# Attention and mixture-of-experts kernel: pieces of the late experts' weights split in other chunks, and the last slot's results in more buffers

## The edit

The 25 half pieces move: from seven in slot 0 and three in each of slots 1 to 6, to 3, 1, 5, 5, 6 and 5 in slots 0 to 5. The high part of a piece at chunk 1 is made one chunk earlier from slot 2 on. The parked load stands between the two halves of the turns, no longer ahead of both. In the last slot the second half of the results of the slot before it is turned back one chunk earlier, and its four results are made in chunks 4 (two), 6 and 7. The last slot's own four results use two more buffers (the tiles of the gathered rows, free by then) and their second half a second PSUM bank.

```diff
-FILL = [*range(1, FC), *(FC * s + c for s in range(1, E) for c in (1, 3, 6))]
-FILL_HI = [*range(1, FC), *(FC * s + c for s in range(1, E) for c in (0, 3, 5))]
+FILL = [FC * s + c for s, chunks in enumerate(((1, 2, 5), (3,), (1, 3, 5, 6, 7), (1, 3, 5, 6, 7), (1, 2, 3, 5, 6, 7), (1, 3, 5, 6, 7))) for c in chunks]
+FILL_HI = [k - 1 if k >= 2 * FC and k % FC == 1 else k for k in FILL]
+LAST = NTP - SUB
...
+        def turned_bank(n):
+            return turn_bank if n < 2 * NS - 1 else bank[0]
...
+        def result_tile(c):
+            return xg[c % 2].bitcast(F32) if LAST <= c < LAST + 2 else y_sb[c % 2]
...
             for s in range(NS - 1):
-                if s == E - 2:
-                    park_in()
                 for half in range(2):
+                    if s == E - 2 and half == 1:
+                        park_in()
                     for i in range(2):
                         turn_tile(s + 1, 2 * half + i)
                     for j in range(NU, len(LATE)):
...
                 pool.indirect_dma_start(out=out, out_offset=bass.IndirectOffsetOnAxis(ap=slot_tok[:, c:c + 1].bitcast(U32), axis=0),
-                                        in_=y_sb[c % 2], in_offset=None, compute_op=ALU.add).then_inc(y_out[c % 2], 16)
+                                        in_=result_tile(c), in_offset=None, compute_op=ALU.add).then_inc(y_out[c % 2], 16)
...
             def result(c):
                 dve.wait_ge(yt_mm, c // 2 + 1)
-                if c >= 2:
+                if LAST <= c < LAST + 2:
+                    dve.wait_ge(xg_turned[c % 2], 32 * (NS - 1))
+                elif c >= LAST + 2:
+                    dve.wait_ge(y_out[c % 2], 16 * (c // 2 - 1))
+                elif c >= 2:
                     dve.wait_ge(y_out[c % 2], 16 * (c // 2))
-                nc.vector.tensor_scalar(y_sb[c % 2], turn_bank[:, c % 2 * D:(c % 2 + 1) * D], slot_w[:, c:c + 1], None, ALU.mult).then_inc(y_ready, 1)
+                turned = turned_bank(c // 2)[:, c % 2 * D:(c % 2 + 1) * D]
+                nc.vector.tensor_scalar(result_tile(c), turned, slot_w[:, c:c + 1], None, ALU.mult).then_inc(y_ready, 1)
...
-                    if c in (4, 5, 7) and s > 0:
+                    if c in (4, 5, 7) and 0 < s < NS - 1:
                         result(SUB * (s - 1) + (4, 5, 7).index(c))
                     if c == 0 and s > 1:
                         result(SUB * (s - 1) - 1)
-                    if k in FILL[0:len(LATE) - NU]:
+                    if s == NS - 1 and c in (4, 6, 7):
+                        result(SUB * (s - 1) + (4, 0, 6, 7).index(c))
+                    if s == NS - 1 and c == 4:
+                        result(SUB * (s - 1) + 1)
+                    if k in FILL:
                         late_lo_part(NU + FILL.index(k))
             hidden_lo(FC * NS - 1)
             yT_copy(NS - 1)
-            for c in range(SUB * (NS - 1) - 1, NTP):
+            for c in range(LAST, NTP):
                 result(c)
...
-                if 2 * s + half > 0:
+                if 0 < 2 * s + half < 2 * NS - 1:
                     pe.wait_ge(y_ready, 2 * (2 * s + half))
...
-                    if c in (3, 6) and s > 0:
-                        turned_result(s - 1, c // 6)
+                    if c == 3 and s > 0:
+                        turned_result(s - 1, 0)
+                    if c == (6 if s < NS - 1 else 5) and s > 0:
+                        turned_result(s - 1, 1)
```

More of the change, by code:

```diff
@@ L853, in _ @@
                         yT_copy(s - 1, c - 1)
-                    if k in FILL_HI[0:len(LATE) - NU]:
+                    if k in FILL_HI:
                         late_hi_part(NU + FILL_HI.index(k))
@@ L1424, in turned_result @@
                     for kc in range(KC):
-                        ins = nc.tensor.transpose(turn_bank[:, i * D + kc * P:i * D + (kc + 1) * P], yT[:, kc, r:r + P], identf[:, :])
+                        ins = nc.tensor.transpose(turned_bank(2 * s + half)[:, i * D + kc * P:i * D + (kc + 1) * P], yT[:, kc, r:r + P], identf[:, :])
                 ins.then_inc(yt_mm, 1)
```

## The computation

```python
x = x + cross_attention(layernorm(x), ctx)        # 16 heads, difference of two softmaxes
h = layernorm(x).reshape(2048, 256)
probs = softmax(h @ gate_w.T)
w, idx = top_k(probs, 2); w = w / w.sum(-1)
combine[token, idx] += w                          # 2048 x 8
for e in range(8):
    g, u = split(h @ gate_up[e].T)                # 1024 each
    acc += combine[:, e:e+1] * (silu(g) * u @ down[e].T)
x = x + acc
```

## The kernel as it stood

| what | value |
|---|---|
| time, three runs | 588.61 us median (584.62 to 589.33) |
| profiled execution, own time / span | 581.16 / 579.2 us |
| TensorE matmul busy | 503.0 us (87% of the span) |
| VectorE / ScalarE / GpSimd busy | 388.4 / 347.2 / 272.6 us |
| TensorE busy in 358.0 to 376.6 (a long slot) | 18.60 us of 18.60 |
| TensorE busy in 376.6 to 393.0 (slot 6) | 16.40 us of 16.40 |
| TensorE busy in 393.0 to 406.0 | 0.71 us of 13.00 |
| VectorE busy in 306.5 to 323.0 | 14.31 us of 16.50 |
| TensorE busy in 562.0 to 579.0 (after the last down product) | 2.17 us of 17.00 |

### Its profile

The page is one execution under the profiler, slowest core; times in us unless marked ns, Lnnn a source line. Parts: engine busy times, 40 slices in busy tenths (PEclk is TensorE's granted clock), DMA queues, the critical chain, the costliest instruction groups (busy, mean ns, idle before and its releaser), DMA issues.

```text
span 579.2 us, 12061 instructions
## 1 busy us (share of the span) xinstructions
PE 503.0 (87%) x3715; PEld 367.5 (63%) x3730; DVE 388.4 (67%) x801; ACT 347.2 (60%) x643; POOL 272.6 (47%) x347
## 2 busy tenths in 40 slices
PE   5577889999997887987899999991999999999970
PEld 3454556767674555433768888881888888777640
DVE  5345567998876764793788887782577677665551
ACT  2210778988887982565877776671565566645530
POOL 5105555657545551004136775523576555654244
PEclk9995899999999996699899999997899999999995
DMA  7657666876767334543867775625464455564124
GB/s 217 200 166 205 206 174 181 260 211 184 237 211 189 123 101 128 173 163 100 193 143 149 156 138 131 126 38 137 92 101 83 84 87 98 97 71 72 19 27 45
DMA packets 88089, 79.87 MB, mean 138 GB/s; under 512 B 49176, under 2 KB 73368, under 8 KB 87896
## 3 DMA queue, kind: packets, MB, share of 16 engines
q1 hardware_dynamic: 76512, 63.38, 39.6%
q0 software_dynamic: 11520, 15.74, 16.9%
HBM read 49.08 MB, written 22.41 MB: 123 GB/s over the span
## 4 chain that ended last, share of the span: by engine, by line
PE 64%; DMA 10%; DVE 9%; ACT 7%; issue 5%; SPq 3%; POOL 2%; ACTq 0%; POOLq 0%; DVEq 0%
PE bank L1396 26%; PE bank L1413 13%; PE bank L1231 4%; PE bank L1217 3%; PE bank L1185 3%; DMA FB<-w 2%; PE bank L1240 2%; PE bank L1425 2%; PE bank L1254 2%; DMA WE<-WE 2%; DVE FB L1117 2%; DVE FB L1121 2%; PE bank L1266 2%; PE bank L1199 2%; ACT FB L837 2%
## 5 line engine op out<-in xcount | busy, mean ns | idle before, releaser
L1396 PE MATMUL bank<-FB,WE 128*128 128x0 bf16 x1440 | 189.7, 282 | 16.0 <-DMA FB<-FB 12.4
L1396 PEld LDWEIGHTS bank<-FB,WE 128*128 x1440 | 138.1, 99 | 46.4 <-issue 15.6
L671 POOL DMA_INDIRECT out<-FB,slot_tok x60 | 99.1, 1652 | 85.7 <-DVE FB L1133 81.8
L1121 DVE TENSOR_TENSOR FB<-FB 128x512 bf16<-128x512 f32 x120 | 83.4, 695 | 46.1 <-ACT FB L837 43.8
L837 ACT ACTIVATE FB<-FB 128x512 bf16<-128x512 f32 x120 | 75.6, 630 | 63.8 <-DVE FB L1117 63.1
L662 POOL DMA_INDIRECT FB<-x_parts,slot_tok x60 | 61.8, 1030 | 94.9 <-DMA FB<-FB 51.9
L1413 PE MATMUL bank<-FB,WE 128*128 128x0 bf16 x720 | 104.3, 281 | 2.3 <-DVE FB L1121 1.8
L1117 DVE TENSOR_TENSOR FB<-FB,bank 128x512 f32<-128x512 f32 x120 | 82.3, 686 | 34.6 <-ACT FB L831 31.9
L831 ACT ACTIVATE FB<-bank 128x512 f32<-128x512 f32 x120 | 71.3, 594 | 44.9 <-PE bank L1396 42.3
L1413 PEld LDWEIGHTS bank<-FB,WE 128*128 x720 | 68.9, 98 | 20.3 <-issue 4.6
L595 POOL TENSOR_TENSOR WE<-FB,WE 128x256 bf16<-128x256 f32 x104 | 67.6, 678 | 23.7 <-ACT WE L702 23.7
(11 more groups left out here) (176 smaller groups left out, 624.8 us busy)
## 6 DMA issues: line engine op xcount, KB each, us to landing
FB<-w SPq DMA_DIRECT2D x26, 512.0 KB, 5.4
WE<-w SPq DMA_DIRECT2D x44, 256.0 KB, 3.4
WE<-q_parts SPq DMA_DIRECT2D x32, 200.0 KB
WE<-x SPq DMA_DIRECT2D x16, 256.0 KB, 5.2
q_parts<-FB SPq DMA_DIRECT2D x32, 128.0 KB
x_parts<-WE SPq DMA_DIRECT2D x20, 128.0 KB, 3.8
out<-WE SPq DMA_DIRECT2D x20, 128.0 KB, 5.3
q_parts<-WE SPq DMA_DIRECT2D x16, 128.0 KB
```

The costliest lines, as they stand in the source:

```text
L671: pool.indirect_dma_start(out=out, out_offset=bass.IndirectOffsetOnAxis(ap=slot_tok[:, c:c + 1].bitcast(U32), axis=0), in_=y_sb[c % 2], in ...
L1121: nc.vector.tensor_tensor(hT[k % 3][:, 1, :], hid[k % 2], hT[k % 3][:, 0, :], ALU.subtract).then_inc(lo_ready, 1)
L1396: ins = nc.tensor.matmul(to, wf[:, bass.ds(at + o, P)], xgT[s % 2][:, 2 * part + kc, :].shape_from_register(long[s % 2]), start=(z == 0), ...
```

## Measured

Change in run time: -3.3%.

The changed kernel took 567.62 us (median of 4 runs, 566.85 to 571.19) against 587.55 us before (median of 4 runs, 584.62 to 589.33); the ratio is 0.9668, 95% interval 0.9612 to 0.9724. A fifth run of the changed kernel took 565.60 us. Beside the experiments the kernel before ran 13 times more; two of these executions, 590.36 and 592.61 us, were in a slower state and are left out, and the other eleven have a median of 584.03 us.

A forecast was written before the change was run, and what follows sets the result against it. TensorE was taken to bound the feed-forward part from the eighth slot on, with one large hole before, at slot 7. Terms: 12.9 - 1.0 + 3.7 = 15.6 us, and 588.6 - 15.6 = 573.0 us; range 567 to 579.

The forecast's parts named there:

- The rival: Start of slot 7, from the follow-up runs: traffic of the 1 MB parked load beside the turns made the hole; no chance given.
- The term of slot 7: Start of slot 7: turns go out during slot 6, so wait and slow matmuls shrink, 12.4 + 1.3 - 0.8 = 12.9 us saved.
- The price in slots 2 to 5: VectorE's loop grows 0.38 us where chunks hold piece and result, 3.0 us at most; mostly hidden by TensorE, counted 1.0 us.
- The tail: Last slot: four scatters follow at 1.88 us, first at about 564.4, last at 570.0, so 3.7 us less.
- the other side: Slots 3 to 7: SyncE sends turns late, five slots wait some 4 us each, 591 us; chance of slower 0.02.

## Review

### Why the prediction was right, and where its terms were off

**Main cause.** The kernel became 3.3% faster mainly because SyncE no longer waits, with all turns of the next slot behind it in its queue, for the last split piece. Before, SyncE stood 20.0 us at the parked load's wait, the four turns of slot 7 went out from 393.05 us on, and TensorE waited 12.41 us. After, it no longer waits there, and the stretch from slot 6 to slot 7 fell from 30.86 to 16.91 us. With the pieces and the parked load changed alone the kernel took 569.79 us against 584.03, ratio 0.9766 (0.9710 to 0.9821). The rest is the tail, where the last slot's results no longer wait for scatters to land: 4.3 us in the traces, and alone 580.63 us, ratio 0.9948 (0.9920 to 0.9975).

**Queue order, not traffic, is most of it.** The rival was that the 1 MB load slowed the turns beside it. With that load cut to 64 KB in the kernel before, the wait was still 9.56 us. With the full load back ahead of the turns, but the last piece early, it was 2.48 us, and with the small load there it was zero. So order made about 9.6 us of the 12.4, and traffic 2.9 us: a turn that took 2.52 us beside the small load took 5.44 us beside the full one. Each wait is read from one profile; how far such a wait varies is seen from a second kernel with the old queue order and the full load, which had 12.60 us.

The Trainium skill, "DMA: Bandwidth & Descriptors", section "Anatomy of one DMA — SWDGE (gpsimd) path", says that DMA engines don't wait on semaphores, and that a wait happens on the issuing sequencer before dispatch. By that rule one unmet wait holds all issues after it in that sequencer's program; the 20.0 us of SyncE agree. The same page of the Trainium skill, section "Issuing engines are not separate DMA queues", says that DMAs started by the scalar, sync or gpsimd engine end up on the same 16 DMA engines and interleave there. The 2.52 and 5.44 us, both of turns that SyncE sent behind SyncE's own load, agree, and so do the rows that GpSimd gathered beside the full load, 5.8 us against 2.85.

**Each half of the repair.** The change splits the last piece in slot 5 and puts the parked load between the two pairs of turns. With the pieces back in their old chunks and the parked load between the halves, only two turns stood behind it, and the wait was 7.65 us. With the pieces early and the parked load ahead of both halves it was 2.48 us. The early last piece is thus the larger part, and the place between the halves removes what is left. The kernel with the 2.48 us and the changed one are not told apart in time (568.35 and 567.62 us).

**The term of slot 7: right in mechanism, too small.** The prediction took 12.4 us of wait and 1.3 us of slow matmuls away and kept 0.8 us of remaining wait, together 12.9 us. Measured were 14.0 us: no wait remained, and the matmuls behind the hole had cost 1.5 us. The prediction took the 13.1 us of two turns, gathers and two turns in the kernel before as the time that they need, and let them begin up to 4 us into slot 6. In the changed kernel they were slower, as the gathers ran beside the parked load: the second pair followed the first after 9.9 us (386.12 to 396.00), against 8.6 us before (393.05 to 401.62). No wait came of it, because the first turn went out 1.5 us into the slot (384.66 to 386.12).

**The price in slots 2 to 5: mis-sized.** The prediction let VectorE's loop grow by 0.38 us wherever a piece and a result share a chunk, 3.0 us at most, and counted 1.0 us. Three profiles with the new chunks and without the hole at slot 4 had 86.57, 86.87 and 86.93 us for slots 1 to 6, against 86.69 before: 0.2 us at most. VectorE's timeline in slot 3 of the changed kernel shows, one after the other, a chunk with a result alone, one with both and one with a piece alone (start us, us, engine, line, operation):

```profile
336.13 0.69 DVE L1130 TENSOR_TENSOR FB<-FB 128x512 bf16<-128x512 f32 x1
...
338.12 0.69 DVE L1130 TENSOR_TENSOR FB<-FB 128x512 bf16<-128x512 f32 x1 [0.30 <-ACT FB L846]
338.72 0.68 DVE L1126 TENSOR_TENSOR FB<-FB,bank 128x512 f32<-128x512 f32 x1
339.32 0.48 DVE L1147 TENSOR_SCALAR FB<-bank,slot_w 128x256 f32<-128x256 f32 x1
339.72 0.68 DVE L1152 TENSOR_TENSOR WE<-WE 128x512 bf16<-128x512 f32 x1
340.31 0.68 DVE L1130 TENSOR_TENSOR FB<-FB 128x512 bf16<-128x512 f32 x1
340.92 0.68 DVE L1126 TENSOR_TENSOR FB<-FB,bank 128x512 f32<-128x512 f32 x1
341.51 0.68 DVE L1152 TENSOR_TENSOR WE<-WE 128x512 bf16<-128x512 f32 x1
342.29 0.69 DVE L1130 TENSOR_TENSOR FB<-FB 128x512 bf16<-128x512 f32 x1
```

Here L1130 is the low part of the hidden values, L1126 the product with the silu, L1147 a result and L1152 a piece. From one L1130 to the next, the chunk with a result alone takes 338.12 - 336.13 = 1.99 us, that with both 340.31 - 338.12 = 2.19 us, and that with a piece alone 342.29 - 340.31 = 1.98 us. The loop grows by 0.2 us, not 0.38. Instructions that follow at once overlap: a piece listed with 0.68 us holds VectorE for 0.59 us from start to start (339.72 to 340.31), and a result of 0.48 for 0.40. Eight chunks of 0.2 us would still be 1.6 us; that TensorE's own work covers the rest is how the prediction argued, and the 0.2 us measured fit it, but no run isolates it.

**The tail: right, slightly small.** The prediction set four scatters 1.88 us apart, from 564.4 to 570.0 us, and counted 3.7 us. Measured were scatters at distances of 1.85 to 1.87 us and a stretch from the last down product on that is 4.3 us shorter. The spacing was right; the first scatter came 2.7 us after the last down product's end, where the prediction had it 3.1 us after. The other 0.2 us lie behind the last scatter's start.

**What the prediction named as the other side: a hole appeared, by another step.** It was that SyncE, waiting for more pieces, sends the turns of slots 3 to 7 late, and five slots wait some 4 us each. The profile of the changed kernel had one such hole, a wait of 3.43 us at the start of slot 4, which with the slower clock behind it cost 5.2 us. Between 318 and 346 us SyncE waited 4.2 us in four waits for pieces, but 11.0 us in six for gathered rows, and a turn that it sent as soon as its rows were there took 6.46 us to land. So the waits for pieces were not what made the hole; slow transfers were, and why they were slow in that execution stays open. Three other profiles with the new chunks had no such wait. One with the old chunks had 1.58 us at the start of slot 3. So such holes come with either placement in some executions; whether the new one makes them more frequent stays open.

**Why the time came out 5.4 us under the prediction.** The sum was 15.6 us: 12.9 from slot 7, 3.7 from the tail, less 1.0. The traces give 14.0 + 4.3 - 0.2 = 18.1 us without the hole at slot 4, so all three terms erred to the same side, by 2.5 us together. The rest is the time that the sum is taken from. The prediction started at 588.6 us. The four runs of the kernel before beside the changed one had a median of 587.55 us, and gave a gain of 19.9 us; eleven further runs had 584.03 us, and against these the gain is 16.4 us. The traces' 18.1 us lie between the two. Part of the distance thus depends on which runs of the kernel before are taken. The part ahead of the first slot alone, which the change doesn't touch, ended between 273.9 and 279.6 us in the eight profiles; where the spread comes from was not looked into.

### What to carry to other kernels

A queue that issues in order should not have a wait for slow work ahead of transfers that the next stage needs soon: look for the longest wait of the issuing queue itself, and either finish its producer earlier or put the entry behind the urgent ones. A large load beside small urgent transfers costs extra even when nothing waits, so let the first of them go ahead of it. For the price of extra work in a loop, read starts and not durations of back-to-back instructions.

### What the runs showed of the hardware

The cost of a hole is more than its wait, and not in proportion to it. The stretch from slot 6 to slot 7 takes 16.91 us without a hole, and what a hole costs is read against that. Granted clock (PEclk) behind the hole at slot 7, with the pieces back in their old chunks, and a wait of 7.65 us (stretch: us, busy time and instructions of each engine, PEclk, DMA share, GB/s):

```profile
402.10:405.00 2.90, 2.87 (x14) 2.03 (x15) 0.00 (x0) 0.05 (x1) 2.29 (x3) 0.50 0.26 72
408.00:411.00 3.00, 3.00 (x29) 2.64 (x28) 1.14 (x2) 2.29 (x4) 2.39 (x3) 1.00 0.38 53
```

and behind the wait of 2.48 us, with the parked load back ahead of the turns:

```profile
396.90:399.00 2.10, 2.10 (x19) 1.85 (x20) 0.50 (x1) 0.57 (x1) 1.72 (x2) 1.00 0.18 39
```

The short hole left the clock at 1.00 (2.4 GHz), and the stretch grew by 2.64 us, 0.16 more than the wait. The hole of 7.65 us brought the clock to 0.50 (1.2 GHz) and cost 10.7 us, 3.0 more than the wait; that of 12.41 us cost 1.5 us more. Two other holes at that place lie between: that of 9.56 us cost 2.7 us more than its wait, and that of 12.60 us, in the kernel with the tail alone changed, 2.2 us more. Behind the 3.43 us at slot 4 the clock was 0.72 in the mean of 6 us, and the hole cost 1.8 us more. So what the slow clock adds to a hole can't be read from the hole's length: it was twice as much behind 7.65 us as behind 12.41 us. The Trainium skill, "TensorE: Matmul & The Clock Gate", section "Part 1: The HAM clock gate (the "warmup" mystery)", names the same two levels, 1.2 GHz for an idle and 2.4 GHz for a busy array, and says that the point of change varies; the 0.50 and 1.00 of these rows agree with the levels.
